# Moving a row's transposes, projection, router and experts to other steps of an attention pipeline

### What does this kernel compute?

```python
# x: (4, 512, 128); 16 heads of 8; 8 experts, 2 chosen per token
def reference(x, W_dq, W_uq, W_dkv, W_uk, W_uv, W_o, We, be, Wg, bg):
    n = layernorm(x)
    Q = heads(n @ W_dq @ W_uq); c = n @ W_dkv
    K = heads(c @ W_uk); V = heads(c @ W_uv)
    s = where(causal, Q @ K.T / sqrt(8), -inf)
    x = x + unheads(softmax(s) @ V) @ W_o
    f = layernorm(x)
    gate, index = top_k(softmax(f @ Wg + bg), 2)
    gate = gate / sum(gate)
    return x + sum(gate * take(f @ We + be, index))
```

### Which lines change?

Rows 0 and 1 get their own POST table: oT0 goes from step 8 to 12, oT1 from 10 to 18, onT from 14 to 22, y from 16 to 24, x2T from 24 to 30 and the logits from 26 to 32, with the layer norm, router and gates moved along. Steps 12, 18, 22 and 30 are steps with a value group, and 24 is one with a turn. Their expert products move 2 to 10 steps later (row 0: 35, 38, 40, 44, 48, 50, 56, 58; row 1: 35, 38, 40, 44, 45, 48, 50, 53). Row 2 keeps the old tables. In PREP, xT of rows 2 and 3 moves two steps later and q one; k and stack of row 2 move one.

```diff
@@ -48,11 +48,14 @@
 BIAS = 33
 
 
-PREP = {2: dict(ln1=33, ln1_var=35, ln1_out=37, ln1_out2=38, xT=44, q=48, k=50, stack=53, v=92),
-        3: dict(ln1=57, ln1_var=59, ln1_out=61, ln1_out2=62, xT=64, q=68, k=72, stack=75, v=140)}
-
-POST = dict(oT0=8, oT1=10, onT=14, y=16, ln2=16, ln2_var=17, ln2_out=19, ln2_out2=20, x2T=24, logits=26, index=26,
-            top=26, gates=26, gates2=28)
+PREP = {2: dict(ln1=33, ln1_var=35, ln1_out=37, ln1_out2=38, xT=46, q=49, k=51, stack=54, v=92),
+        3: dict(ln1=57, ln1_var=59, ln1_out=61, ln1_out2=62, xT=66, q=69, k=72, stack=75, v=140)}
+
+POST_NEAR = dict(oT0=8, oT1=10, onT=14, y=16, ln2=16, ln2_var=17, ln2_out=19, ln2_out2=20, x2T=24, logits=26, index=26,
+                 top=26, gates=26, gates2=28)
+POST_FAR = dict(oT0=12, oT1=18, onT=22, y=24, ln2=24, ln2_var=25, ln2_out=27, ln2_out2=28, x2T=30, logits=32, index=32,
+                top=32, gates=32, gates2=34)
+POST = (POST_FAR, POST_FAR, POST_NEAR)
 
 PADS = {2: 28, 3: 58}
 WEIGHTS = 34
@@ -60,7 +63,9 @@
 
 LAST_ROW = dict(oT0=209, onT=211, y=213)
 
-MOE = (30, 32, 34, 38, 40, 44, 48, 50)
+MOE_NEAR = (30, 32, 34, 38, 40, 44, 48, 50)
+MOE_FAR = (35, 38, 40, 44, 45, 48, 50, 53)
+MOE = (MOE_FAR[:4] + (48, 50, 56, 58), MOE_FAR, MOE_NEAR)
 
 AT_END = ((2, 6), (2, 7))
 
@@ -287,7 +292,7 @@
         def due(step, now, late=0):
 
             rows = [r for r in PREP if step in PREP[r] and PREP[r][step] == now - late]
-            rows += [r for r in range(B - 1) if step in POST and POST[step] + NF * (2 * r + 3) == now - late]
+            rows += [r for r in range(B - 1) if step in POST[r] and POST[r][step] + NF * (2 * r + 3) == now - late]
             return rows
 
         def last_row_due(step, now):
@@ -296,10 +301,10 @@
         def experts_due(now, late=0):
 
             return [(r, k) for r in range(B - 1) for k in range(2 * T)
-                    if MOE[k] + NF * (2 * r + 3) == now - late and (r, k) not in AT_END]
+                    if MOE[r][k] + NF * (2 * r + 3) == now - late and (r, k) not in AT_END]
 
         MA_ORDER = sorted([(PREP[r][step], step, r) for r in PREP for step in ("xT", "q", "k", "v")] +
-                          [(MOE[k] + NF * (2 * r + 3), "lo", T * r + k // 2) for r in range(B - 1) for k in range(0, 2 * T, 2)])
+                          [(MOE[r][k] + NF * (2 * r + 3), "lo", T * r + k // 2) for r in range(B - 1) for k in range(0, 2 * T, 2)])
 
         def ma_free(pe, step, n):
```

### What does the profiler show before the change?

How to read it: one execution, slowest core, us unless ns; L and a number is a source line. 1 busy time by engine, 2 the same in 40 slices (tenths; PEclk the granted TensorE clock), 3 DMA queues, 4 the chain that set the end, 5 groups by cost and what they waited for, 6 DMA issues and landing times.

```text
span 228.6 us, 6912 instructions
## 1 busy us (share of the span) xinstructions
PE 198.9 (87%) x2736; PEld 98.7 (43%) x2736; DVE 163.5 (72%) x473; ACT 124.4 (54%) x277; POOL 79.3 (35%) x122
## 2 busy tenths in 40 slices
PE   7989997898889678989998899899979799997980
PEld 2453443353344335643543465344435354454430
DVE  5547969877976688897749788876678942136876
ACT  3392005465745546646668547476675567773370
POOL 7389990102212200102654110055550101616654
PEclk9999998599979999999999999999999999999997
DMA  5255542462223422100000000000000000000001
GB/s 143 56 152 127 139 131 96 129 157 58 83 97 92 118 93 96 49 3 3 16 11 17 11 3 7 3 0 19 24 13 3 3 3 4 11 16 11 0 11 46
DMA packets 16847, 11.74 MB, mean 51 GB/s; under 512 B 4432, under 2 KB 16432, under 8 KB 16816
## 3 DMA queue, kind: packets, MB, share of 16 engines
q1 hardware_dynamic: 15072, 9.58, 15.0%
q0 software_dynamic: 768, 1.57, 2.5%
q10 hardware_dynamic: 976, 0.16, 0.4%
HBM read 1.73 MB, written 1.05 MB: 12 GB/s over the span
## 4 chain that ended last, share of the span: by engine, by line
PE 49%; DVE 26%; POOL 8%; ACT 7%; issue 6%; DMA 1%; SPq 1%; ACTq 0%; DVEq 0%; POOLq 0%
PE PV L719 9%; DVE MX L1105 8%; DVE TOK L1085 5%; PE SM L652 5%; PE SA L697 4%; PE MB L794 3%; PE MB L596 3%; PE MA L794 3%; POOL RS L498 3%; PE SA L691 3%; PE SM L646 3%; DVE ST L1067 2%; PE MA L617 2%; ACT FT L951 2%; PE MB L736 2%
## 5 line engine op out<-in xcount | busy, mean ns | idle before, releaser
L1105 DVE TENSOR_REDUCE MX<-SM 128x1 f32<-128x512 f32 (+5 forms) x192 | 98.6, 552 | 25.8 <-PE SM L652 25.0
L930 ACT ACTIVATE PR<-SA 128x512 f32<-128x512 f32 x136 | 78.2, 599 | 55.8 <-PE SA L697 50.4
L652 PE MATMUL SM<-KS,QS 64*64 64x64 bf16 (+7 forms) x512 | 57.9, 292 | 0.0
L697 PE MATMUL SA<-QS,KS 64*64 64x64 bf16 (+5 forms) x504 | 47.6, 287 | 0.0
L646 PE MATMUL SM<-MSK,identb 64*64 64x64 bf16 (+1 forms) x384 | 41.7, 217 | 6.5 <-DVE MX L1105 6.2
L719 PE MATMUL PV<-PR,VB 128*32 128x256 f32 (+7 forms) x544 | 40.9, 413 | 0.0
L523 POOL TENSOR_TENSOR PROD<-PROD 128x512 f32<-128x512 f32 x12 | 15.3, 1273 | 56.0 <-ACT PROD L967 56.0
L691 PE MATMUL SA<-MSK,identb 64*64 64x128 bf16 (+2 forms) x272 | 30.3, 230 | 2.9 <-ACT PR L930 1.6
L691 PEld LDWEIGHTS SA<-MSK,identb 64*64 64x64 bf16 x272 | 13.7, 106 | 38.4 <-ACT PR L930 24.0
L498 POOL TENSOR_TENSOR RS<-VE,mhalf 128x4 f32<-128x4 f32 (+1 forms) x9 | 8.6, 950 | 54.3 <-DVE VE L1075 54.2
L646 PEld LDWEIGHTS SM<-MSK,identb 64*64 64x64 bf16 x384 | 19.4, 106 | 16.6 <-DVE MX L1105 11.7
(11 more groups left out here) (165 smaller groups left out, 254.0 us busy)
## 6 DMA issues: line engine op xcount, KB each, us to landing
QS<-PT SPq DMA_DIRECT2D x48, 64.0 KB, 2.1
KS<-PT POOLq DMA_DIRECT2D x24, 64.0 KB, 2.3
KS<-PT SPq DMA_DIRECT2D x24, 64.0 KB, 2.1
X<-in_L_attn_x_dram SPq DMA_DIRECT2D x4, 256.0 KB, 3.6
QS<-ZR SPq DMA_DIRECT2D x8, 128.0 KB, 3.1
KS<-ON SPq DMA_DIRECT2D x8, 128.0 KB, 2.9
out_dram<-TOK SPq DMA_DIRECT2D x15, 64.0 KB, 1.5
WE<-in_L_ffn_We_dram SPq DMA_DIRECT2D x1, 512.0 KB, 5.4
```

What stands on the lines that cost most here:

```text
L652: last = pe.matmul(bank[SUB * s:SUB * s + SUB, SUB * c * j:SUB * c * (j + 1)], QS[k, b, h, SUB * i:SUB * c], KS[k, b, h, 0:SUB * c], start ...
L697: last = pe.matmul(bank[SUB * s:SUB * s + SUB, at:at + SUB * n], KS[k, b, h, SUB * i:SUB * i + SUB], QS[k, b, h, SUB * q:SUB * (q + n)], s ...
L930: act.activation(PR[:, turn_of % NPR, q:q + m, 0:w], att_bank(u, t)[:, :].rearrange("p (j w) -> p j w", j=m), ACT.Exp, scale=SCALE).then_i ...
L1105: dve.tensor_reduce(MX[:, u % 2, q:q + m, c - 1], SM[F % NSM][:, 0:m * SUB * c].rearrange("p (j w) -> p j w", j=m), AX.X, ALU.max).then_in ...
```

### How fast was the old version?

| | before |
|---|---|
| time, median of 3 | 231.58 us |
| the profiled execution's own time | 230.39 us |
| its span in the profile | 228.6 us |
| TensorE matmul busy | 198.9 us (87%) |
| VectorE busy | 163.5 us (72%) |
| ScalarE busy | 124.4 us (54%) |
| GpSimd busy | 79.3 us (35%) |
| mean granted TensorE clock | 0.971 |

### What happened to the run time?

The kernel now needs 4.4% more time.

The changed kernel takes 241.75 us (median of 4 runs, 239.76 to 242.81) against 231.46 us: a ratio of 1.0443, 95% interval 1.0391 to 1.0495. It is 10.3 us slower. The profiled executions (242.81 and 230.39 us) lie further apart than the medians: their spans differ by 12.4 us. Times are medians of all runs, while the ratios and their intervals leave out the slow ones, over 1.5% above the fastest of the same kernel.

The account below looks back on a forecast made before the run. TensorE was taken to set the pace in rows 0 and 1, leaning on VectorE, at most three score banks ahead of the maxima. Terms: -3.0 - 0.5 + 3.8 + 0.5 = +0.8 us, so 232.4 us, range 229.5 to 234.4.

Parts of the forecast that it names:

- the waits for the value sums and their normalisation: Rows 0 and 1, TensorE's 1.0 us and 0.5 us waits: both go, 1.5 us per row, 3.0 us for two rows.
- maxima are waited for 3.4 us a row instead of 1.5: Rows 0 and 1, behind the turn and at the router: crowded VectorE adds 1.9 us per row, 3.8 us for two.
- a later xT: Rows prepared ahead: moving xT later should save about another 0.5 us.
- moving the experts: Rows 0 and 1, at the router: fewer experts hide its 2.4 us hold-up of maxima; no size of its own.
- wider gaps between long pieces in a row's first half: First half of rows 0 and 1: wider gaps between TensorE's long pieces give about 0.5 us more.

### Why was the prediction wrong?

The main cause: the change takes long products away from the places where they covered VectorE and ScalarE. TensorE stands there and runs at the pace of the maxima, and its granted clock falls to half around the gaps. In the profile, rows 0 and 1 had no half clock before and 17.0 us after. For the same 2736 instructions TensorE was busy for 206.0 us instead of 198.9, which is 7.1 of the 12.4 us by which the span grew; 5.3 us is idle time. With 28 useless products put into the waits of rows 0 and 1 the clock was full there, their stretch fell from 97.86 to 92.15 us, and the kernel became 3.0 us faster, 238.79 us. The same stretch took 87.72 us before, so about 4.4 us of its loss remains at full clock, the products' own cost included.

By moves, beside 231.1 us for the kernel before: the preparation of rows 2 and 3 alone gave 235.04 us (+3.9); the experts moved as well 240.64 us (+5.6); POST (what follows a finished row) on top, with row 0's last experts, 241.75 us (+1.1). The last step is no larger than the spread of the runs.

- Forecast: the waits for the value sums and their normalisation, 1.5 us a row, go. Right: both are gone from rows 0 and 1.
- Forecast: maxima are waited for 3.4 us a row instead of 1.5, because the projection, the residual and the router crowd VectorE behind the turn (the step that transposes the maxima). The crowding came, in another place. The waits for maxima stayed at 1.9 us in row 1 (1.2 and 0.7), as before with the turn's own 0.4 us counted in. The new waits are 2.0 us for exponentials and 0.7 us for the normalised tokens: the router's small exponential stands in ScalarE's queue, waits 1.07 us for VectorE, and holds the attention's exponentials behind it. All waits of row 1 grew from 3.7 to 5.1 us, by 1.4 us where the forecast had 0.4 (1.9 less 1.5). This step was right about a longer wait, wrong about the engine that holds TensorE, and it took the wait for the whole loss.
- Forecast: a later xT (the transposes ahead of a prepared row's projections q and k) saves 0.5 us. This failed in sign. The 0.7 us wait for the tokens went, but q's wait for the copy of xT (none before, 0.8 us after) and k's wait for q's remainder (0.8 to 1.4 us) grew, since the distance from xT to q shrank from four steps to three. With only the preparation put back on its old steps the changed kernel took 237.78 us, 4.0 us less.
- Forecast: moving the experts was only named, as fewer products to hide the router, inside the 1.9 us a row. This is the largest term that was mis-sized. With POST on its old steps, and preparation and experts moved, the kernel still took 240.64 us, 5.6 us more than with the preparation alone. With useless products in its waits and the clock full, its rows 0 and 1 took 91.14 us, against 88.16 us for the kernel before with the same products: 3.0 us (the preparation's part included), most of it where seven maxima run in a chain (3.54 us) and an expert product used to come after every two steps. The rest of its loss there is clock: 93.28 us without the products.
- Forecast: wider gaps between long pieces in a row's first half, 0.5 us. No row stood behind this term, and no run measured it apart.
- Not forecast: the clock. The sum priced each wait at its length. Beside the wait of 1.08 us at the router lay 6.8 us at half clock, in which an expert product took 1.92 us instead of 1.02. The Trainium skill, page "TensorE: Matmul & The Clock Gate", section "A second HAM failure mode: psum-queue depth-cycling", tells of a kernel in which short idle spells between groups of products, as it cycled through banks, sent the clock back and forth. The trace agrees in part: the three falls in rows 0 and 1 came inside, or 0.8 us behind, waits of 1.1 to 1.2 us, but not every such wait had one.

What stays open: what tips the clock. With the preparation put back, row 0 of the changed kernel had the same waits of 1.22 and 1.11 us at full clock, and took 43.60 us instead of 46.53. In the kernel with the preparation alone, 6.8 us of half clock (84.3 to 91.1 us) began within the 1.0 us wait for row 0's sums, and none came beside the same wait in row 1. So a part of where half clock falls is chance as far as these runs show; that the changed kernel gets more of it is not, as the mean granted clock of all its four runs (0.942 to 0.955) lay below that of all twenty runs of the kernel before beside the experiments (0.957 to 0.979). The preparation's 3.9 us are split only by estimate: 1.7 us ahead of row 0's sums, the average over the profiles with and without it, and the rest behind them, where the preparation alone showed half clock and no more idle time. A version with POST moved and the experts left early was not tried, as experts cannot run ahead of their tokens.

### What carries over to other kernels?

Count which long product covers which burst of the other engines before moving one: a busy engine's long pieces are also the time in which its partners drain its banks. Put no small step that waits for a third engine (here the router's exponential) into a queue on which the pacing engine depends. And price a gap on TensorE at more than its length: compare busy time for the same number of instructions together with the granted clock by windows, before looking for more waits. Busy time alone is not enough, as it rose by 2.6 us at full clock too when the experts moved and the same products were in both kernels.

### What was not expected of the hardware?

Half clock can outlast the gap beside it: TensorE's wait ended at 156.35 us, from 157 to 161 us it was busy without a break, and the granted clock was still 0.50. By the times of an expert product (1.92 us instead of 1.02) the 6.8 us at half clock cost at most about 3.2 us, an estimate, three times the gap of 1.08 us. But waits of the same lengths also passed at full clock. With useless products of zeros in the waits (bf16, 512 columns) the clock was 1.00 through rows 0 and 1 in both kernels with moved experts that had them, and these were 2.4 and 3.0 us faster; in one of them row 2, which had no such products, then showed 6.8 us at half clock.
